# Output products of a state-space layer turned round, and a layer norm whose mean comes from a product

### What is the reference?

```python
x = x + cross_attention(layernorm(x), ctx, Wq, Wk, Wv, Wo)     # x: 128 rows of 512
h = layernorm(x)
u, gate = split(h @ W_in.T)                                    # 1024 channels each
u = silu(causal_conv4(u) + conv_b)
dt, Bm, Cm = split(u @ Wx.T)                                   # 32, 16, 16 columns
dt, Bm, Cm = rmsnorm(dt), rmsnorm(Bm), rmsnorm(Cm)
delta = softplus(dt @ Wdt.T + dt_bias)
# per channel d and state n of 16: s = exp(delta A) s + delta u B;  y = sum over n of s C
y = (y + u * D_param) * silu(gate)
x = x + y @ W_out.T                                            # 1024 -> 512
h = layernorm(x)
x = x + (silu(h @ Wg) * (h @ Wu)) @ Wd                         # 512 -> 1792 -> 512; Wg, Wu, Wd are dequantized
```

### Which lines change?

`mamba_out` has its operands exchanged: a tile of `w_out` is now the stationary side, in four blocks of 128 columns, and `y2` the moving one, so that bank 2 holds x transposed. The old x enters it by four products with the identity, behind one product of 512 columns whose weights are zeros. `mean_out` sums in bank 3 the product of `y2` with the row sums of `w_out` (`w_sum`), which gives each row's sum, spread over all partitions; the row sums of six tiles are made by VectorE (`w_sums`), those of two by ScalarE. The x less its mean goes to `x_T`, from which the first gate and up products are made without the factor 1/std; this factor (`rstd_b`) is made from the sum of squares by way of `spread`, and is applied to the first gate products, to the first group's hidden values, and to `x_n2`, which the later groups read. The residual is added within the down products, and the mean at the end. There are four `y2` buffers in place of two. In the loop over tiles, the sums of tile 2 now stand ahead of the second `turn` and of the output products of tiles 0 and 1.

```diff
@@ -103,6 +103,9 @@
         ident_r = fixed.put("ident_r", [P, P], F32R)
+        w_sum = fixed.put("w_sum", [P, DT])
+        x_sum = fixed.put("x_sum", [P, 1])
+        mean_t = fixed.put("mean_t", [P, 1])
         zs = fixed.at
@@ -182,7 +185,9 @@
         dt_t = small.put("dt_t", [R + 1, T])
-        y2 = [at(q_at + 2048 + 512 * i, f"y2{i}", [P, T]) for i in range(2)]
+        y2 = [at(q_at + 2048 + 512 * i, f"y2{i}", [P, T]) for i in range(4)]
+        mean_b, rstd_b, sq_sum = [at(q_at + 2048 + 512 * i, n, [P, T]) for i, n in enumerate(("mean_b", "rstd_b", "sq_sum"))]
+        x_n2 = x_res[:, :].rearrange("p (k t) -> p k t", k=KD)
@@ -763,13 +768,22 @@
                     take_turned(1)
+                if i == 4:
+                    act.wait_ge(q["wout_in"], 48)
+                    for m in range(6, DT):
+                        act.activation(x_n[:, :], w_out[2][:, m - 6, :], ACT.Copy,
+                                       accum_out=w_sum[:, m:m + 1]).then_inc(q["ws_act"], 1)
+                        act.wait_ge(q["ws_act"], m - 5)
             act.preload_act_table_set("natural_log_exp_and_others")
-            act.wait_ge(q["stat_ok"], 3)
-            rstd(stats[:, 7:8], norm[:, 0:1], eps[:, 0:1]).then_inc(q["rstd_ok"], 1)
+            act.wait_ge(q["m_filled"], 1)
+            act.activation(mean_b[:], banks[3][:, 0:T], ACT.Copy, scale=1.0 / D).then_inc(q["mb_ok"], 1)
+            act.wait_ge(q["xT_ok"], 2)
+            act.activation(y_out[:, :].rearrange("p (k t) -> p k t", k=KD), x_T, ACT.Square).then_inc(q["sqT_ok"], 1)
+            act.wait_ge(q["var_filled"], 1)
+            chain(act.activation(rstd_b[:], banks[4][:, 0:T], ACT.Ln, bias=eps[:, 0:1], scale=1.0 / D))
+            act.activation(rstd_b[:], rstd_b[:], ACT.Exp, scale=-0.5).then_inc(q["rb_ok"], 1)
             act.preload_act_table_set("silu_and_others")
-            take_nT(2)
-            act.wait_ge(q["xn_ok"], 6)
-            act.activation(x_res[:], banks[2][:, :], ACT.Copy).then_inc(q["x_new"], 1)
+            act.activation(mean_t[:], banks[4][:, T:T + 1], ACT.Copy).then_inc(q["mean_ok"], 1)
@@ -780,10 +794,11 @@
                 n = min(GI, IT - GI * m) * T
-                act.wait_ge(q["gate_filled"], m + 1)
+                act.wait_ge(*((q["gate_filled"], m + 1) if m else (q["fs_g"], 1)))
                 if m >= 2:
                     act.wait_ge(q["h_part"], m - 1)
-                act.activation(f_sig[m % 2][:, 0:n], banks[2 * (m % 2)][:, 0:n], ACT.Silu).then_inc(q["fs_a"], 1)
+                src = banks[2 * (m % 2)] if m else f_sig[0]
+                act.activation(f_sig[m % 2][:, 0:n], src[:, 0:n], ACT.Silu).then_inc(q["fs_a"], 1)
                 if GI * m < SPLIT:
@@ -949,6 +964,7 @@
             norm_rows(1)
+            dve.tensor_scalar(x_sum[:], stats[:, 6:7], float(D), None, ALU.mult).then_inc(q["ws_dve"], 1)
             take_nT(1)
@@ -970,6 +986,13 @@
+
+            def w_sums(m):
+
+                dve.wait_ge(q["wout_in"], 48)
+                dve.tensor_reduce(w_sum[:, 3 * m:3 * m + 3], w_out[m][:], AX_X, ALU.add).then_inc(q["ws_dve"], 1)
+
+            w_sums(0)
             dve.wait_ge(q["u_ok"], len(CONV))
@@ -997,6 +1020,7 @@
+            w_sums(1)
             dve.wait_ge(*scaled(max(u for u in range(len(units)) if slots[u] == 0)))
@@ -1007,13 +1031,13 @@
                 dve.wait_ge(q["y_filled"], i + 1)
-                if i >= 2:
-                    dve.wait_ge(q["y2_used"], i - 1)
+                if i >= 4:
+                    dve.wait_ge(q["y2_used"], i - 3)
                 y = banks[6 + i % 2][:, 0:T]
                 if i < EARLY:
-                    last = dve.tensor_tensor(y2[i % 2][:], y, g_first[:, i, :], ALU.mult)
+                    last = dve.tensor_tensor(y2[i % 4][:], y, g_first[:, i, :], ALU.mult)
                 else:
-                    last = dve.scalar_tensor_tensor(y2[i % 2][:], y, 0.5, g_s[:, i, :], ALU.mult, ALU.mult)
+                    last = dve.scalar_tensor_tensor(y2[i % 4][:], y, 0.5, g_s[:, i, :], ALU.mult, ALU.mult)
                 last.then_inc(q["y2_ok"], 1)
@@ -1080,11 +1104,25 @@
             gate_out(DT - 1)
-            dve.wait_ge(q["y2_used"], DT)
-            norm_rows(2)
-            take_nT(2)
+            dve.wait_ge(q["mb_ok"], 1)
+            dve.wait_ge(q["xo_filled"], 1)
+            for half in range(2):
+                k = slice(KD // 2 * half, KD // 2 * (half + 1))
+                dve.tensor_tensor(x_T[:, k, :], banks[2][:, k.start * T:k.stop * T].rearrange("p (k t) -> p k t", t=T),
+                                  mean_b[:, :].rearrange("p (k t) -> p k t", k=1).to_broadcast([P, KD // 2, T]),
+                                  ALU.subtract).then_inc(q["xT_ok"], 1)
             zero_unit()
+            dve.wait_ge(q["sqT_ok"], 1)
+            dve.tensor_reduce(sq_sum[:], y_out[:, :].rearrange("p (k t) -> p t k", k=KD), AX_X,
+                              ALU.add).then_inc(q["ss_ok"], 1)
             zero_unit()
+            each_rstd = rstd_b[:, :].rearrange("p (k t) -> p k t", k=1).to_broadcast([P, KD, T])
+            dve.wait_ge(q["rb_ok"], 1)
+            dve.wait_ge(q["xT_ok"], 2)
+            dve.tensor_tensor(x_n2, x_T, each_rstd, ALU.mult).then_inc(q["xn2_ok"], 1)
+            dve.wait_ge(q["gate_filled"], 1)
+            dve.tensor_tensor(f_sig[0][:, :].rearrange("p (i t) -> p i t", t=T), banks[0][:, :].rearrange("p (i t) -> p i t", t=T),
+                              each_rstd, ALU.mult).then_inc(q["fs_g"], 1)
@@ -1103,8 +1141,11 @@
                 dve.wait_ge(q["up_filled"], m + 1)
-                dve.tensor_tensor(hs, f_sig[m % 2][:, 0:n], banks[2 * (m % 2) + 1][:, 0:n],
-                                  ALU.mult).then_inc(q["h_part"], 1)
+                last = dve.tensor_tensor(hs, f_sig[m % 2][:, 0:n], banks[2 * (m % 2) + 1][:, 0:n], ALU.mult)
+                if m == 0:
+                    chain(last)
+                    last = dve.tensor_tensor(h_T[:, 0:GI, :], h_T[:, 0:GI, :], each_rstd, ALU.mult)
+                last.then_inc(q["h_part"], 1)
                 if whole:
@@ -1115,8 +1156,8 @@
             dve.wait_ge(q["down_filled"], 1)
-            dve.wait_ge(q["x_new"], 1)
-            dve.tensor_tensor(y_out[:], banks[5][:, :], x_res[:], ALU.add).then_inc(q["fin_ok"], 1)
+            dve.wait_ge(q["mean_ok"], 1)
+            dve.tensor_scalar(y_out[:], banks[5][:, :], mean_t[:, 0:1], None, ALU.add).then_inc(q["fin_ok"], 1)
@@ -1390,9 +1431,26 @@
                     pe.wait_ge(q["wout_in"], 48)
-                    pe.matmul(banks[2][:, :], ident[:], x_res[:], start=True, stop=False)
-                last = pe.matmul(banks[2][:, :], y2[i % 2][:], w_out[i // 3][:, i % 3, :], start=False, stop=(i == DT - 1))
-                last.then_inc(q["y2_used"], 1)
+                    pe.wait_ge(q["zero_ok"], 2)
+                    pe.matmul(banks[2][:, :], dA0[:, N // 2, 0:1].to_broadcast([P, P]), x_res[:], start=True, stop=False)
+                    for k in range(KD):
+                        pe.matmul(banks[2][:, k * T:(k + 1) * T], x_res[:, k * P:(k + 1) * P], ident[:],
+                                  start=False, stop=False)
+                for k in range(KD):
+                    last = pe.matmul(banks[2][:, k * T:(k + 1) * T], w_out[i // 3][:, i % 3, k * P:(k + 1) * P], y2[i % 4][:],
+                                     start=False, stop=(i == DT - 1 and k == KD - 1))
+                if i == DT - 1:
+                    last.then_inc(q["xo_filled"], 1)
+
+            def mean_out(i):
+
+                pe.wait_ge(q["y2_ok"], i + 1)
+                pe.wait_ge(*((q["ws_dve"], 2 + i // 3) if i < 6 else (q["ws_act"], i - 5)))
+                if i == 0:
+                    pe.matmul(banks[3][:, 0:T], x_sum[:, 0:1].to_broadcast([P, P]), ident[:], start=True, stop=False)
+                last = pe.matmul(banks[3][:, 0:T], w_sum[:, i:i + 1].to_broadcast([P, P]), y2[i % 4][:],
+                                 start=False, stop=(i == DT - 1))
+                last.then_inc(*((q["y2_used"], 1) if i < DT - 1 else (q["m_filled"], 1)))
@@ -1417,15 +1475,17 @@
                     pe.wait_ge(q["delta_ok"], 2 + i)
-                elif i < DT - 1:
-                    for k in range(0 if i == 2 else i - 1, i):
-                        mamba_out(k)
+                elif 2 < i < DT - 1:
+                    if i == 3:
+                        mean_out(0)
+                        mean_out(1)
+                    mamba_out(i - 1)
+                    mean_out(i - 1)
                 else:
...
                 pe.matmul(banks[6 + i % 2][:, 0:T], d_diag[:, i, :], u_c[:, i, :], start=True, stop=False)
-                if 1 <= i <= 2:
-                    turn(i - 1)
                 if i == 1:
+                    turn(0)
                     outer_quarter(2)
@@ -1438,7 +1498,13 @@
                 last.then_inc(q["y_filled"], 1)
+                if i == 2:
+                    turn(1)
+                    mamba_out(0)
```

(31 more changed lines are left out.)

### Where does the old version spend its time?

How to read it: one execution, slowest core, us unless ns; L and a number is a source line. 1 busy time by engine, 2 the same in 40 slices (tenths; PEclk the granted TensorE clock), 3 DMA queues, 4 the chain that set the end, 5 groups by cost and what they waited for, 6 DMA issues and landing times.

```text
span 355.2 us, 5810 instructions
## 1 busy us (share of the span) xinstructions
PE 337.7 (95%) x2115; PEld 289.0 (81%) x2115; DVE 251.8 (71%) x422; ACT 193.1 (54%) x447; POOL 183.6 (52%) x156
## 2 busy tenths in 40 slices
PE   7998999999989999999999999999967998999996
PEld 6798999999968787677777667699965777889994
DVE  3737454856679868778785455654999999868992
ACT  4443533335366676466448756245999858343430
POOL 1464567579217763798399348694045578300000
PEclk9999999999999999999999999999989999999999
DMA  7834401200066579787989698997005000069000
GB/s 268 284 77 140 151 3 59 75 0 2 0 205 204 110 140 277 271 155 242 361 193 221 235 309 268 302 340 301 2 0 177 4 0 2 0 167 356 13 0 31
DMA packets 26255, 52.80 MB, mean 149 GB/s; under 512 B 3026, under 2 KB 18514, under 8 KB 25715
## 3 DMA queue, kind: packets, MB, share of 16 engines
q1 hardware_dynamic: 23920, 47.84, 44.1%
q10 hardware_dynamic: 2306, 4.59, 4.0%
HBM read 52.16 MB, written 0.26 MB: 148 GB/s over the span
## 4 chain that ended last, share of the span: by engine, by line
PE 79%; DVE 11%; issue 4%; DMA 2%; ACT 2%; POOL 1%; SPq 0%; DVEq 0%; ACTq 0%; POOLq 0%
PE bank L1126 17%; PE bank L1128 16%; PE bank L1127 16%; PE bank L1474 7%; DVE dBu L1032 6%; PE bank L1162 4%; PE bank L1187 4%; PE bank L1438 3%; PE bank L1151 2%; DMA w_raw<-in_wv 2%; PE bank L1312 2%; PE bank L1323 1%; PE bank L1394 1%; PE bank L1133 1%; DVE dBu L1039 1%
## 5 line engine op out<-in xcount | busy, mean ns | idle before, releaser
L643 ACT ACTIVATE PH<-bank 128x512 fp32r<-128x512 f32 x68 | 40.7, 598 | 42.7 <-PE bank L1128 42.6
L943 DVE TENSOR_TENSOR PL<-bank,PH 128x512 fp32r<-128x512 f32 x68 | 46.4, 687 | 24.1 <-ACT bank L644 20.8
L881 DVE TENSOR_REDUCE part_max<-bank 128x2 f32<-128x512 f32 (+1 forms) x72 | 44.1, 655 | 3.5 <-PE bank L1162 3.3
L644 ACT ACTIVATE bank<-bank 128x512 f32<-128x512 f32 x68 | 40.4, 594 | 0.0
L507 POOL TENSOR_SCALAR HH<-c_raw 128x1024 fp32r<-128x1024 f32 x7 | 19.4, 2771 | 33.8 <-PE bank L1128 21.8
L1438 PE MATMUL bank<-dBu,ident 128*128 128x128 f32 x256 | 31.7, 283 | 2.9 <-DVE dBu L1039 2.7
L1438 PEld LDWEIGHTS bank<-dBu,ident 128*128 128x128 f32 x256 | 30.6, 199 | 4.0 <-DVE dBu L1039 4.0
L1126 PE MATMUL bank<-PH,VH 128*97 128x512 f32 (+1 forms) x70 | 30.0, 429 | 0.0
L722 ACT ACTIVATE bank<-delta,a_par 128x127 f32<-128x127 f32 x88 | 26.2, 353 | 5.6 <-DVE dBu L1032 5.6
L1126 PE MATMUL bank<-QH,KH 97*128 97x512 f32 x68 | 27.5, 404 | 1.3 <-DVE PL L943 0.5
L1126 PE MATMUL bank<-HH,WKH 128*128 128x256 f32 x96 | 27.8, 289 | 0.6 <-POOL HH L507 0.3
(11 more groups left out here) (196 smaller groups left out, 852.0 us busy)
## 6 DMA issues: line engine op xcount, KB each, us to landing
c_raw<-in_ctx SPq DMA_DIRECT2D x8, 512.0 KB, 4.9
w_gate<-in_gate_w SPq DMA_DIRECT2D x4, 896.0 KB, 5.6
w_up<-in_up_w SPq DMA_DIRECT2D x4, 896.0 KB, 9.6
w_raw<-in_wq SPq DMA_DIRECT2D x4, 768.0 KB, 5.1
WO<-in_wo SPq DMA_DIRECT2D x4, 768.0 KB, 10.1
w_dn<-in_down_w SPq DMA_DIRECT2D x3, 768.0 KB, 8.0
w_inu<-in_w_in ACTq DMA_DIRECT2D x1, 2048.0 KB, 13.7
w_out<-in_w_out SPq DMA_DIRECT2D x2, 768.0 KB, 6.1
```

What stands on the lines that cost most here:

```text
L643: act.activation(PH[s % NP][:], scores[s % 3][:, :], ACT.Exp, scale=SCALE)
L644: act.activation(scores[s % 3][:, :], scores[s % 3][:, :], ACT.Exp, scale=SCALE).then_inc(q["exp_ok"], 1)
L881: last = dve.tensor_reduce(part_max[:, 2 * m:2 * m + 2, j], bk[:, 0:2 * w].rearrange("p (g t) -> p g t", g=2), AX_X, ALU.max)
L943: dve.tensor_tensor(PL[s % NP][:], scores[s % 3][:, :], PH[s % NP][:].bitcast(F32), ALU.subtract).then_inc(q["pl_ok"], 1)
```

### What were the times without the change?

| | |
|---|---|
| median of 3 runs | 357.26 us |
| profiled execution | 357.13 us |
| its span | 355.2 us |
| TensorE busy (matmuls) | 337.7 us, 95% |
| VectorE busy | 251.8 us, 71% |
| ScalarE busy | 193.1 us, 54% |
| GpSimd busy | 183.6 us, 52% |

### What was predicted before the run?

VectorE was taken to bound the later scan tiles and to be full in the FFN up to its last split. 357.26 + 3.1 + 2.7 - 2.6 + 2.3 = 362.8 us, taken as 362.0 for overlapping waits; range 357.8 to 365.0.

### Faster or slower?

New time over old: 1.0263, so slower.

The changed kernel takes 365.98 us (median of 4 executions, 365.18 to 370.1) against 357.25 before: the ratio is 1.0263, with a 95% interval of 1.0221 to 1.0305. By the medians it is 8.7 us slower, outside the predicted range. In the ratios of this document an execution over 1.5% above the fastest of its kernel is left out as slow; the medians hold every execution.

The account below looks back on a forecast made before the run.

Parts of the forecast that it names:

- the cost of the wait: Start of the scan stage: three row sums waiting for all of w_out delay VectorE's copy to near 247.3 us, plus 3.1.
- Tiles 2 and 3: Scan tiles: tile 2's sums come earlier, minus 0.9; moved products delay tile 3's by some 3.5 us; together plus 2.7.
- Step into the FFN: Last output products to first gate product: statistics, root, normalizing, transposes and copies go, one subtraction stays; minus 2.6 us.
- FFN: In the FFN: TensorE gains 1.3 us of work, VectorE four operations and waits, making its last split late; plus 2.3 us.
- The rival that was named: Whole kernel: w_out lands before VectorE asks, tile 3's sums and FFN additions hide in slack; 353.8 us, chance 0.12 faster.

### Why was the prediction wrong?

The forecast was 362.0 us (357.8 to 365.0), slower; the kernel took 365.98. The direction was right, the size was not: of four terms the one for the wait was too small by more than 2 us.

**The main cause.** VectorE's first row sum of w_out was put ahead of the copy from which all of the state-space parameters follow, and it waits for the last part of w_out. With the sums reading data that had already landed, the changed kernel took 360.58 us, 5.4 less, and with that one sum and its wait added alone, the kernel before took 364.47 us instead of 357.37 (6.0 us more by the ratio, 7.1 by the medians). So of the 8.7 us lost, 5.4 are this wait and what follows from it (6.3 of 9.4 us if one goes by the ratios to the kernel before measured beside each, 1.0087 and 1.0263). The work of the sum, 1.75 us where 1.6 was estimated, costs nothing: without the wait it ended before the copy's data were there. The Trainium skill, in "VectorE: DVE Perf Modes", section "Rules for kernel authors", calls `tensor_reduce` the slowest kind of VectorE operation and tells one to expect the 1x rate. In these traces it is no slower than the elementwise product by C of the same 1,536 elements, 1.75 us for either, and its speed was not what cost.

**The wait was for data that the sum does not read.** w_out arrives in three parts and the first sum reads the first, but it waits for all three. In the changed kernel's trace the first part had landed at 242.5 us, VectorE asked at 243.2, and the wait ended with the last part at 249.1. In the other three traces with the wait the first part had landed at 238.4 to 241.5 us, 2.4 us or more before VectorE asked. No run here waits for the first part alone, so what that would give is not shown; the run without the wait, 360.58 us, is the nearest to it.

**The step that failed: the cost of the wait.** The forecast had the last part of w_out land at 245.7 us, as in the trace before the change, and the copy start near 247.3, which is plus 3.1 us; 5.4 were measured. The landing was not a fixed number, and what an idle TensorE does to its clock was left out. In the run with the old order in tile 2 the landing was at 245.7 and the copy at 247.40, to a tenth as forecast, TensorE's products behind it kept their time, and that execution (361.44 us) took 3.0 us more than the profiled one with the same order and no wait (358.44). In the profile of the changed kernel the same part was issued 3.7 us later and the sum could start at 249.13, the copy at 250.80. Over the four traces in which VectorE waited, the sum started at 245.07, 245.73, 248.88 and 249.13 us. The program reads nothing of w_out before 275 us in the old kernel, so there a landing some microseconds later was free; the change put it on the path, and with it its scatter. The forecast took one execution's landing for the landing. In the profiled execution of the changed kernel the wait's whole cost can be read: against the profiled one without the wait (370.1 and 360.57 us, 9.5 apart) the copy came 5.9 us later, and with the lower clock the stretch to tile 2's first scan took 2.9 us more and the next, to tile 3's output, 0.7 more.

**What the forecast left out: TensorE's clock.** TensorE has nothing to do while VectorE waits. After 5.40 us of idling its granted clock was 0.66 of the full 2.4 GHz on average between 252.3 and 262.0 us (0.50, the lower level of 1.2 GHz, up to 258.0), and 28 products that take 3.39 us took 5.45. After the next idle time, 3.23 us, a product of 512 columns took 2.07 us in place of 1.10. With 16 extra matmuls put into the wait, the 28 products took 3.39 us and the stretch from the copy to tile 2's first scan 25.33 us in place of 28.18; in the medians that run was only 0.9 us faster (365.04 us), so how much of the 5.4 us is the clock's stays open. The Trainium skill states in "TensorE: Matmul & The Clock Gate", section "Why this matters for your kernels", that gaps between bursts of matmuls bring the array back to the slower clock; the trace agrees. An idle time alone did not decide it, though: with 2.56 us of it the products stayed at 3.39 us in one run, with 2.02 us they took 4.78 in another. Nor does a lower clock always cost: in the kernel before it was 0.89 on average from 255 to 270 us and in the run without the wait 1.00, and both took 25.32 us from the copy to tile 2's first scan.

**Tiles 2 and 3: forecast plus 2.7, measured plus 2.74** (tile 2's first scan to tile 3's output, 19.08 us before, 21.82 in the run without the wait, at full clock). Tile 2's output came 0.96 us earlier in it, where 0.9 was forecast, and tile 3's waited 2.48 us for TensorE. I had not seen that more than half of this is the new order itself: with the old order, but all of the change's work, the same stretch takes 20.17 us, and the kernel without the wait went from 360.58 to 358.59 us when its order was put back. In the old order the output products of tiles 0 and 1 stand where TensorE otherwise idles until tile 2 has been multiplied by C (0.97 us in the changed kernel); in the new one they stand where tile 3's sum is already wanted. Nor had I seen that ScalarE, which copies the turned tiles before it makes tile 4's decays, now waits 4.14 us for TensorE's turn, and VectorE 0.99 us for those decays; since tile 3's output waits for TensorE in any case, this did not come on top.

**Step into the FFN: forecast minus 2.6, measured minus 2.48.** Statistics, root, transposes and two copies are gone from between the last gated output and the first gate product; the copy of the mean is over while the last products run, and one subtraction is left: 2.88 us instead of 5.36. This is what the change was able to win, and it won it.

**FFN: forecast plus 2.3, measured plus 2.68.** TensorE's added work was a little larger than my 1.3 us: 0.74 us for the sum of squares and the mean, 0.89 for the residual. VectorE came late with the low part of the third group, as forecast, and TensorE idled 0.68 us for it; from the first of the down products around that wait to the last it took 7.44 us instead of 6.48, so plus 0.96 where I had 1.0. The end behind them took 0.10 us more. These four make the 2.68; no run took the FFN's part by itself. The split that VectorE made at 344.65 us before, in the changed kernel, and the product that waits for it:

```profile
359.47 0.68 DVE L1154 TENSOR_TENSOR h_L<-h_T,h_H 128x512 fp32r<-128x512 f32 x1
...
360.30 0.48 PE L1167 MATMUL bank<-w_dnH,h_H 128*128 128x512 f32 x1 [0.68 <-DVE h_L L1154]
```

**The balance.** Three terms of fixed size, 2.74 - 2.48 + 2.68 = 2.9 us, were forecast as 2.4; the run without the wait measured 3.2. The fourth was forecast as 3.1 and measured as 5.4. The forecast also took 0.8 us off its own sum of 362.8, for waits that might overlap, and the terms as measured, 2.9 + 5.4 = 8.3 of the 8.7 us, show no such gain. And even with the wait gone and the old order, the kernel is 1.1 us slower than before (358.59 against 357.50): the 2.5 us won at the step into the FFN are given back within the FFN and in tile 3.

**The rival that was named** (w_out lands before VectorE asks, and the rest hides in slack: 353.8 us) fails on both conditions: in no trace had all of w_out landed when VectorE asked, and with sums that need not wait the kernel still took 360.58 us.

### What carries over to other kernels?

A cheap operation is priced by its work only if its inputs are there: before one is moved to an earlier idle time, look up when each input lands, whether the wait asks for more than the operation reads, and how far that moves from run to run, since a transfer that nobody waits for shows no cost however late it is. A wait on the path of one engine idles the others as well, and TensorE can come back from it at a lower clock (in two of three traces here), so price the products behind the wait too. When work is moved past a product that another engine wants, follow the order for one tile further: what the first tile gains, the next can lose.

### What was not expected of the hardware?

The same transfer of 512 KB, issued behind the same ones, was issued between 234.3 and 239.9 us and could first be used between 245.1 and 249.1 us in seven traces of kernels that do nearly the same work up to there. Much of the scatter comes from another transfer: among the waits of SyncE ahead of w_out is one for the last part of the input weights `w_ing`, and in all seven traces the first part of w_out was issued within 0.2 us of that. From its issue, at 225.3 to 226.9 us, that part of `w_ing` took 6.5 us to land in one trace and 10.4 in the changed kernel's. What makes it slower in one execution than in another is open.

An idle time of 2.02 us was followed by a lower clock of TensorE in one trace (0.50 from 249.8 to 252.0 us) and one of 2.56 us was not in another (1.00 up to 262 us), so from the length of one gap alone the clock could not be told here.
